# A new sequence for the work of layer one in a two-layer graph kernel on eight cores

## The chip, the cores and the metric

One Trainium2 chip. The kernel runs on 8 cores; core b works on batch element b, and the cores exchange nothing. The time is the device time of the slowest core in microseconds. Each core has TensorE (PE; its weight loads PEld), VectorE (DVE), ScalarE (ACT), GpSimd (POOL) and SyncE (SP), which here only issues loads and stores.

## The reference

For each of 8 graphs of 2048 nodes with 64 features, `adj` is a dense 2048 x 2048 array in f32:

```python
# layer one
Ws = 0.5 * (W + W^T)                      # W is adj
K  = Ws * sigmoid(U @ U.T)                # U: 2048 x 16
d  = rsqrt(max(K.sum(-1), 1e-12))
x  = layernorm(x + w_scale * (K * d[:,None] * d[None,:]) @ x)
# layer two
A  = adj + I
x  = layernorm(x + (A @ x) / A.sum(2))
```

## The kernel before, in words

Rows and columns are cut into 16 blocks of 128, four blocks make a chunk of 512 columns. The blocks are taken in nine groups, (0), (1), (2,3), (4,5) ... (14,15), numbered 0 to 8. Only the upper triangle of the symmetric K is computed. A *tile* (g, c) is the adjacency of group g against chunk c, rows and columns, loaded by one or several DMAs from SyncE in a fixed sequence; a *strip* is one row block against one chunk. There are 40 strips, numbered along the tiles: strip12 and 13 belong to tile (2,2), strip20 and 21 to (3,3), strip28 and 29 to (5,2), strip36 and 37 to (7,3), strip38 and 39 to (8,3).

The steps of layer one, by the names in the tables:

- move and stat (L778): U is split in bf16 parts and turned on TensorE; VectorE copies the result to SBUF.
- strip n: TensorE transposes the strip's column blocks into a PSUM bank (L541), one transpose for a block; VectorE adds the row blocks (L759). Strips 30, 31, 34 and 35 are not transposed: they are loaded both ways, `in_w`, and VectorE adds them in SBUF.
- gate n: one TensorE multiply for the logits (L550), ScalarE's sigmoid (L650; L645 for the four loaded strips, which stays in PSUM).
- k n: VectorE multiplies both and accumulates the row sum (L771). For a loaded strip it thereby frees the gate's bank, for another the strip's bank.
- turn g.h: TensorE transposes the finished blocks of group g against those of h (L576), ScalarE copies them and sums (L671). own g is the one block inside a group (L569, L661).
- degree g (L783) on VectorE, z g on GpSimd (L886, L888, L893): the factor d of a group and x scaled by it. degree g waits for the k's and for the copies that belong to the group.
- diagonal m on GpSimd adds the identity to a diagonal block for layer two (L899).
- prod m.p: z of block m times two chunks of K (pair p), in two multiplies side by side on column halves of TensorE (L558); each f32 multiply shows as two records, so a prod as four.
- y, then center, scale and first: layer one's layer norm. layer, out, norm, last, second: layer two (L600) and its layer norm.

Six PSUM banks are handed out in a ring, in the sequence in which move, stat, strip, gate, turn and own stand in TensorE's table: a step takes the bank of the sixth step before it and waits until that one's reader is done (`pe_bank_free`). Every engine runs its own table from left to right and waits by semaphores. The tables are written out in the kernel (`PE_ORDER`, `ACT_ORDER`, `DVE_ORDER`, `POOL_ORDER`); a step that must wait holds all behind it on its engine. SyncE's sequence comes from the list of loads and is not in a table.

Of the kernel before, what the change touches and what calls it, by code (L numbers as in the profile page):

```python
# [166 lines left out]
def straight_slot(m, c):  # L167
# [22 lines left out]


PE_ORDER = """
    move0 stat0 move1 move2 move3 gate0 strip0 gate1 gate2 gate3 gate4 gate5 stat1 gate6 turn0.2 stat2 strip1
    gate7 gate8 strip2 gate9 gate10 gate11 gate12 strip3 gate13 strip4 gate14 gate15 strip5 turn1.2 gate16
    turn0.1 strip6 stat3 prod0.1 strip7 gate17 strip8 prod0.0 strip9 turn0.8 gate18 turn0.3 own2 gate19 strip10
    strip11 gate20 prod1.1 gate21 turn1.7 turn0.4 turn0.5 gate22 strip12 gate23 turn1.8 turn0.6 strip13 gate24
    turn0.7 strip14 strip15 turn1.5 turn1.6 gate25 gate26 prod1.0 gate27 turn1.3 turn1.4 strip16 gate28 gate29
    strip17 prod3.0 prod2.0 turn2.3 strip18 strip19 turn3.4 prod3.1 turn2.4 strip20 own3 strip21 prod2.1 turn2.7
    turn2.6 strip22 turn2.5 turn2.8 strip23 strip24 strip25 own4 prod4.1 prod5.1 strip26 turn3.7 turn3.6 turn3.8
    strip27 prod4.0 turn3.5 strip28 strip29 gate30 gate31 prod5.0 prod7.1 prod7.0 prod6.1 prod6.0 gate32 own5  # L200
    turn4.5 strip32 turn4.6 strip33 gate33 turn5.8 turn4.8 turn5.7 turn5.6 own6 gate34 gate35 prod9.1 prod9.0
    prod8.0 prod8.1 gate36 gate37 gate38 strip36 turn4.7 turn6.7 strip37 turn6.8 strip38 strip39 own7 prod11.1
    prod10.1 turn7.8 gate39 own8 prod11.0 prod13.0 prod10.0 prod12.0 prod15.0 prod14.0 prod15.1 y0 prod14.1
    prod13.1 prod12.1 layer0.0 layer1.0 y1 layer2.0 layer3.0 layer0.1 layer1.1 layer4.0 layer5.0 layer2.1
    layer6.0 layer7.0 layer8.0 layer9.0 layer10.0 layer11.0 layer12.0 layer13.0 layer14.0 layer15.0 layer3.1
    layer4.1 layer5.1 out0 layer6.1 layer7.1 layer8.1 layer9.1 layer10.1 layer11.1 layer12.1 layer13.1 layer14.1
    layer15.1 layer0.2 layer1.2 layer2.2 layer3.2 out1 layer4.2 layer5.2 layer6.2 layer7.2 layer8.2 layer9.2
    layer10.2 layer11.2 layer12.2 layer13.2 layer14.2 layer15.2 layer0.3 layer1.3 layer2.3 layer3.3 layer4.3
    layer5.3 out2 layer6.3 layer7.3 layer8.3 layer9.3 layer10.3 layer11.3 layer12.3 layer13.3 layer14.3
    layer15.3 out3  # L210
"""
ACT_ORDER = """
    stack1 gate0 gate1 gate2 gate3 gate4 gate5 gate6 turn0.2 gate7 gate8 gate9 gate10 gate11 gate12 gate13
    gate14 gate15 turn1.2 gate16 turn0.1 gate17 turn0.8 gate18 turn0.3 own2 gate19 gate20 gate21 turn1.7 turn0.4
    turn0.5 gate22 gate23 turn1.8 turn0.6 gate24 turn0.7 turn1.5 turn1.6 gate25 gate26 gate27 turn1.3 turn1.4
    gate28 gate29 turn2.3 turn3.4 turn2.4 own3 turn2.7 turn2.6 turn2.5 turn2.8 own4 turn3.7 turn3.6 turn3.8
    turn3.5 gate30 gate31 gate32 own5 turn4.5 turn4.6 gate33 turn5.8 turn4.8 turn5.7 turn5.6 own6 gate34 gate35
    gate36 gate37 gate38 turn4.7 turn6.7 turn6.8 own7 turn7.8 gate39 own8 y0 y1 out0 out1 out2 out3 store0
"""
DVE_ORDER = """  # L220
    move0 stat0 move1 move2 strip0 move3 k0 stat1 strip1 stat2 k1 strip2 k2 strip3 k3 strip4 degree0 k4 strip5
    k5 strip6 stat3 k6 strip7 strip8 k7 k8 degree1 strip9 k9 strip10 strip11 k10 k11 strip12 k12 strip13 k13
    strip14 strip15 k14 k15 degree2 strip16 strip17 k16 k17 strip18 strip19 k18 k19 strip20 strip21 k20 k21
    degree3 strip22 k22 strip23 k23 strip24 strip25 k24 k25 strip26 k26 strip27 k27 degree4 strip28 strip29 k28
    k29 strip30 strip31 k30 k31 strip32 degree5 k32 strip33 k33 strip34 strip35 k34 k35 degree6 strip36 k36
    strip37 strip38 k37 k38 degree7 strip39 k39 degree8 center0 scale0 center1 center2 scale1 center3 scale2
    center4 scale3 center5 scale4 center6 scale5 center7 scale6 scale7 norm0 norm1 last0 last1 norm2 norm3 last2
    last3
"""
POOL_ORDER = """  # L230
    diagonal0 diagonal1 z0 diagonal2 z1 diagonal3 z2 diagonal4 diagonal5 z3 diagonal6 diagonal7 z4 diagonal8
    diagonal9 diagonal10 z5 diagonal11 z6 diagonal12 diagonal13 diagonal14 z7 diagonal15 z8 ones0 first0 first1
    first2 first3 first4 first5 first6 first7 second0 second1 second2 second3
"""

# [776 lines left out]
```

## Time and profile before

| | before |
|---|---|
| time, median of 3 runs | 119.57 us (119.55 to 119.67) |
| profiled execution, its own time | 119.8 us |
| its span, slowest core (core 0) | 118.1 us |
| spans of the other cores | 116.7 to 118.0 us |
| PE busy | 106.3 us (90%), 790 instructions |
| DVE busy | 81.8 us (69%) |
| ACT busy | 51.5 us (44%) |
| POOL busy | 29.8 us (25%) |
| loads `v_sb<-in_v` | 19 MB in all read, until about 65 us |

Busy time is that of instructions; a busy TensorE overlaps one matmul's end with the next one's start, so its work is better read from the distance between starts. "idle before <-releaser" names what ended a wait. Each time counts from the span's start on its core.

### The profile page before, as it was taken

What the parts mean: (1) busy time and instruction counts of PE and PEld (TensorE: products, weight loads), DVE (VectorE), ACT (ScalarE), POOL (GpSimd) and SP (SyncE); (2) the same over time, 40 slices, a digit from 0 to 9 for tenths busy, and PEclk for the clock granted to TensorE, in tenths of its full rate; (3) what the DMA queues carried; (4) which work ended last, traced back from release to release, by engine and by line L of the source; (5) the groups of instructions that cost most, each with busy time, mean ns of one, the idle gap of its engine ahead of it and who ended that gap; (6) DMA issues with size and microseconds to landing.
All of it is one profiled execution on the core that took longest, in us unless ns stands there. A gap on an engine that the chain in (4) does not pass through costs nothing.

```text
span 118.1 us, 2386 instructions; the slowest of 8 cores (116.7 to 118.1 us)
## 1 busy us (share of the span) xinstructions
PE 106.3 (90%) x790; PEld 64.5 (55%) x790; DVE 81.8 (69%) x298; ACT 51.5 (44%) x212; POOL 29.8 (25%) x62
## 2 busy tenths in 40 slices
PE   5967886999999999999989999999999999999910
PEld 4853554455744658563464473333566666679700
DVE  1898899966967779877395592217999102989871
ACT  5637996197992749275189594022000002010000
POOL 2001005150034006006035265402544100053121
PEclk9999999999999999999999999999999999999995
DMA  2999899999999999999982003100000000000301
GB/s 54 174 268 283 279 346 299 350 326 312 328 283 328 320 338 353 301 299 325 339 296 89 0 0 115 65 0 6 0 0 3 6 0 0 0 0 6 133 0 44
DMA packets 8220, 19.68 MB, mean 167 GB/s; under 512 B 1040, under 2 KB 2320, under 8 KB 8208
## 3 DMA queue, kind: packets, MB, share of 16 engines
q1 hardware_dynamic: 8064, 19.47, 52.2%
q8 instruction: 6, 0.10, 0.3%
q10 hardware_dynamic: 144, 0.07, 0.2%
q14 instruction: 6, 0.05, 0.1%
HBM read 19.01 MB, written 0.52 MB: 165 GB/s over the span
## 4 chain that ended last, share of the span: by engine, by line
PE 53%; SPq 17%; DMA 16%; DVE 5%; issue 4%; POOL 2%; POOLq 1%; ACT 0%
PE acc L558 19%; PE acc L600 18%; DMA v_sb<-in_v 16%; SPq L941 16%; PE banks L576 7%; PE banks L541 5%; POOL rstd L913 2%; PE banks L550 2%; PE banks L587 1%; SPq L950 1%; PE banks L610 1%; DVE k_sb L846 1%; PE banks L600 1%; POOLq L318 1%; DVE k_sb L843 1%
## 5 line engine op out<-in xcount | busy, mean ns | idle before, releaser
L558 PE MATMUL acc<-k_sb,z_sb 128*64 128x512 f32 x128 | 30.6, 603 | 0.1
L671 ACT ACTIVATE k_sb<-banks 128x256 f32<-128x256 f32 (+1 forms) x71 | 23.5, 357 | 9.5 <-PE banks L576 9.4
L759 DVE TENSOR_TENSOR banks<-v_sb,banks 128x512 f32<-128x512 f32 (+3 forms) x36 | 21.1, 604 | 7.9 <-PE banks L541 7.6
L650 ACT ACTIVATE k_sb<-banks 128x512 f32<-128x512 f32 (+3 forms) x36 | 17.6, 539 | 12.6 <-PE banks L550 10.3
L771 DVE SCALAR_TENSOR_TENSOR k_sb<-banks,k_sb 128x512 f32<-128x512 f32 (+3 forms) x36 | 20.8, 597 | 2.8 <-ACT k_sb L650 2.4
L600 PE MATMUL acc<-v_sb,u_both 128*64 128x256 f32 (+1 forms) x184 | 21.3, 389 | 0.0
L541 PE MATMUL banks<-ident,v_sb 128*128 128x128 f32 x120 | 18.3, 277 | 0.3
L576 PE MATMUL banks<-ident,k_sb 128*128 128x128 f32 x113 | 16.9, 278 | 1.6 <-DVE k_sb L771 1.6
L600 PEld LDWEIGHTS acc<-v_sb,u_both 128*64 128x64 f32 x184 | 13.0, 137 | 7.6 <-issue 0.9
L576 PEld LDWEIGHTS banks<-ident,k_sb 128*128 128x128 f32 x113 | 12.6, 140 | 7.4 <-DVE k_sb L771 2.8
L541 PEld LDWEIGHTS banks<-ident,v_sb 128*128 128x128 f32 x120 | 13.7, 140 | 5.0 <-issue 2.5
L671 ACT ACTIVATION_READ_ACCUMULATOR k_sb<-banks 128x1 f32 x71 | 15.8, 224 | 0.0
L558 PEld LDWEIGHTS acc<-k_sb,z_sb 128*64 128x64 f32 x128 | 7.9, 136 | 13.6 <-issue 11.0
L899 POOL TENSOR_TENSOR v_sb<-v_sb,ident 128x128 f32<-128x128 f32 x16 | 7.7, 487 | 26.1 <-DVE banks L759 26.0
L550 PE MATMUL banks<-u_both 128*128 128x512 bf16 (+3 forms) x40 | 12.2, 350 | 2.3 <-DVE u_both L778 1.7
L684 ACT ACTIVATE k_sb<-acc 128x512 f32<-128x512 f32 (+1 forms) x2 | 1.0, 490 | 21.0 <-PE acc L600 21.0
L913 POOL TENSOR_TENSOR rstd<-var,minus_half 128x2 f32<-128x2 f32 (+2 forms) x4 | 4.5, 1129 | 19.2 <-DVE var L851 19.2
L886 POOL TENSOR_SCALAR d_sb<-deg 128x2 f32<-128x2 f32 (+1 forms) x9 | 2.0, 220 | 27.2 <-DVE deg L783 27.2
L907 POOL TENSOR_TENSOR rstd<-var,minus_half 128x2 f32<-128x2 f32 x8 | 5.6, 697 | 10.7 <-DVE var L810 10.7
L550 PEld LDWEIGHTS banks<-u_both 128*128 128x128 bf16 x40 | 3.7, 99 | 7.6 <-DVE u_both L778 2.7
L600 PE MATMUL banks<-v_sb,u_both 128*64 128x128 f32 x128 | 7.6, 274 | 0.0
L600 PEld LDWEIGHTS banks<-v_sb,u_both 128*64 128x64 f32 x128 | 7.0, 137 | 0.4 <-issue 0.2
(61 smaller groups left out, 94.7 us busy)
## 6 DMA issues: line engine op xcount, KB each, us to landing
v_sb<-in_v SPq DMA_DIRECT2D x21, 512.0 KB, 16.5
v_sb<-in_v SPq DMA_DIRECT2D x20, 256.0 KB, 8.0
k_sb<-in_w SPq DMA_DIRECT2D x2, 512.0 KB, 17.8
k_sb<-in_x SPq DMA_DIRECT2D x1, 512.0 KB, 3.2
v_sb<-in_v SPq DMA_DIRECT2D x2, 128.0 KB, 6.0
z_sb<-in_x SPq DMA_DIRECT2D x2, 128.0 KB, 11.2
z_sb<-in_x SPq DMA_DIRECT2D x1, 256.0 KB, 19.5
out_x<-k_sb SPq DMA_DIRECT2D x1, 256.0 KB, 2.1
```

Source lines behind the costliest of these rows:

```text
L541: t = pe.transpose(bank[:, q * P:(q + 1) * P], v_block(strip_first(m, c) + q, m), ident[:, :])
L550: pe.matmul(bank_of("gate", (s,))[:, 0:width], u_stat[:, m * P:(m + 1) * P], u_move[:, first * P:first * P + width], start=True, stop=True ...
L558: mm = pe.matmul(acc[C * h:C * (h + 1), pair, :], z_sb[:, place(m), :], k_row(m, 2 * pair + h), start=(m == 0), stop=True, skip_group_chec ...
L576: t = pe.transpose(bank[:, at:at + P], block_of_k(r, q), ident[:, :])
L600: mm = pe.matmul(y2_bank[n][C * h:C * (h + 1), at:at + (end - q) * P], z1[:, place(m), 0:C], v_two(m, q + h * G, end + h * G), start=(m == ...
L650: act.activation(strip(m, c), bank, ACT.Sigmoid).then_inc(gate_ready, 1)
L671: act.activation(dst, src, ACT.Copy, accum_out=row_parts[:, place(q), turned_slot(g):turned_slot(g) + 1]).then_inc(kt_kept, 1)
L759: v.tensor_tensor(out, rows, other, ALU.add).then_inc(s_ready, 1)
L771: v.scalar_tensor_tensor(out=dst, in0=both, scalar=0.5, in1=factor, op0=ALU.mult, op1=ALU.mult, accum_out=row_parts[:, place(m), slot:slot ...
L899: g.tensor_tensor(block, block, ident[:, :], ALU.add).then_inc(diag_added, 1)
L913: g.tensor_tensor(of_piece(rstd, piece), of_piece(var, piece), of_piece(minus_half, piece), ALU.pow).then_inc(rstd2_ready, 1)
L941: sp.dma_start(dst, src).then_inc(tile_in[t], 16)
```

## The change

Four tables of step names are written anew for layer one; each holds the same names as before. Nothing else differs: the loads, the sizes, the functions, layer two. The tables shift `kernel.py` by one line, so L541 of before is L542 of after, and so on. As an example of the diff, two lines of TensorE's table and the VectorE and GpSimd changes:

```diff
-    strip17 prod3.0 prod2.0 turn2.3 strip18 strip19 turn3.4 prod3.1 turn2.4 strip20 own3 strip21 prod2.1 turn2.7
+    prod3.0 prod2.0 prod3.1 strip18 turn2.4 turn3.4 strip19 turn2.3 turn1.3 gate29 strip20 strip21 prod2.1 own3
...
-    move0 stat0 move1 move2 strip0 move3 k0 stat1 strip1 stat2 k1 strip2 k2 strip3 k3 strip4 degree0 k4 strip5
+    move0 stat0 move3 move1 move2 strip0 strip1 k0 k1 stat1 strip2 k2 strip3 k3 strip4 degree0 k4 stat2 strip5
...
-    diagonal9 diagonal10 z5 diagonal11 z6 diagonal12 diagonal13 diagonal14 z7 diagonal15 z8 ones0 first0 first1
+    diagonal9 z5 diagonal10 diagonal11 z6 diagonal12 diagonal13 diagonal14 z7 diagonal15 z8 ones0 first0 first1
```

TensorE around strip20 (tile (3,3)), before; L558 are products (x2 is one prod), L541 strips, L576 turns, L569 own3:

```order
L558 MATMUL acc<-k_sb,z_sb 64x512 x4
L576 MATMUL banks<-ident,k_sb 128x128 x4
L541 MATMUL banks<-ident,v_sb 128x128 x8
L576 MATMUL banks<-ident,k_sb 128x128 x4
L558 MATMUL acc<-k_sb,z_sb 64x512 x2
L576 MATMUL banks<-ident,k_sb 128x128 x4
L541 MATMUL banks<-ident,v_sb 128x128 x4
L569 MATMUL banks<-ident,k_sb 128x128
L541 MATMUL banks<-ident,v_sb 128x128 x4
L558 MATMUL acc<-k_sb,z_sb 64x512 x2
```

and in the new kernel, from the same products on:

```order
L559 MATMUL acc<-k_sb,z_sb 64x512 x6
L542 MATMUL banks<-ident,v_sb 128x128 x4
L577 MATMUL banks<-ident,k_sb 128x128 x8
L542 MATMUL banks<-ident,v_sb 128x128 x4
L577 MATMUL banks<-ident,k_sb 128x128 x6
L551 MATMUL banks<-u_both 128x384
L542 MATMUL banks<-ident,v_sb 128x128 x8
L559 MATMUL acc<-k_sb,z_sb 64x512 x2
L570 MATMUL banks<-ident,k_sb 128x128
L577 MATMUL banks<-ident,k_sb 128x128 x8
```

prod3.1 has joined the two products ahead of strip18, turn1.3 (the last two of the row of six) and gate29 stand just ahead of strip20, and own3 follows prod2.1.

TensorE behind strip28 and strip29, from gate30 and gate31 (L550) to own6 (L569, the second one), before:

```order
L550 MATMUL banks<-u_both 128x512 x2
L558 MATMUL acc<-k_sb,z_sb 64x512 x10
L550 MATMUL banks<-u_both 128x256
L569 MATMUL banks<-ident,k_sb 128x128
L576 MATMUL banks<-ident,k_sb 128x128 x4
L541 MATMUL banks<-ident,v_sb 128x128 x2
L576 MATMUL banks<-ident,k_sb 128x128 x4
L541 MATMUL banks<-ident,v_sb 128x128
L550 MATMUL banks<-u_both 128x128
L576 MATMUL banks<-ident,k_sb 128x128 x16
L569 MATMUL banks<-ident,k_sb 128x128
```

and in the new kernel:

```order
L551 MATMUL banks<-u_both 128x512
L559 MATMUL acc<-k_sb,z_sb 64x512 x4
L577 MATMUL banks<-ident,k_sb 128x128 x8
L551 MATMUL banks<-u_both 128x512
L559 MATMUL acc<-k_sb,z_sb 64x512 x4
L570 MATMUL banks<-ident,k_sb 128x128
L551 MATMUL banks<-u_both 128x256
L577 MATMUL banks<-ident,k_sb 128x128 x4
L551 MATMUL banks<-u_both 128x128
L542 MATMUL banks<-ident,v_sb 128x128 x3
L577 MATMUL banks<-ident,k_sb 128x128 x12
L570 MATMUL banks<-ident,k_sb 128x128
```

Here the row of five products has become two groups of two, prod5.0 having gone to prod4.0 ahead of strip28; between the groups stand turn4.7 and turn4.5 (x8) and gate31. turn4.6 is the L576 row of four behind the 128x256 gate (gate32). strip32 and strip33 come after it in one row of three, and turn5.8 has left the row of four turns that stood ahead of own6.

Toward the end, TensorE from gate38 (L550, 128x256) and strip36 (L541, x4) to the long row of products, before:

```order
L550 MATMUL banks<-u_both 128x256
L541 MATMUL banks<-ident,v_sb 128x128 x4
L576 MATMUL banks<-ident,k_sb 128x128 x8
L541 MATMUL banks<-ident,v_sb 128x128 x3
L576 MATMUL banks<-ident,k_sb 128x128 x4
L541 MATMUL banks<-ident,v_sb 128x128 x3
L569 MATMUL banks<-ident,k_sb 128x128
L558 MATMUL acc<-k_sb,z_sb 64x512 x4
L576 MATMUL banks<-ident,k_sb 128x128 x4
L550 MATMUL banks<-u_both 128x128
L569 MATMUL banks<-ident,k_sb 128x128
L558 MATMUL acc<-k_sb,z_sb 64x512 x14
```

and in the new kernel, from strip36 on:

```order
L542 MATMUL banks<-ident,v_sb 128x128 x4
L577 MATMUL banks<-ident,k_sb 128x128 x8
L542 MATMUL banks<-ident,v_sb 128x128 x5
L577 MATMUL banks<-ident,k_sb 128x128 x4
L551 MATMUL banks<-u_both 128x256
L570 MATMUL banks<-ident,k_sb 128x128
L559 MATMUL acc<-k_sb,z_sb 64x512 x4
L551 MATMUL banks<-u_both 128x128
L577 MATMUL banks<-ident,k_sb 128x128 x4
L542 MATMUL banks<-ident,v_sb 128x128
L570 MATMUL banks<-ident,k_sb 128x128
L559 MATMUL acc<-k_sb,z_sb 64x512 x16
```

prod8.0 has come from a group ahead of these rows and is one of the eight products of the last row (x14 has become x16), strip39 stands behind turn7.8, and gate38 has moved from ahead of strip36 to just ahead of own7, and prod10.1 from prod11.1 to the last row, prod11.0 having taken its place.

## Rows read from the trace of the kernel before

**Rows 1.** The cores view: span and mean granted clock of cores 0 and 2.
```profile
core 0: 118.1 us, clock 0.987
...
core 2: 118.0 us, clock 0.986
```

**Rows 2.** The page's slices of the span, TensorE, core 0.
```profile
PE   5967886999999999999989999999999999999910
```

**Rows 3.** TensorE in time, core 0: start us, us, engine, line, operation, count, idle.
```profile
40.79 0.66 PE L576 MATMUL banks<-ident,k_sb 128*128 128x128 f32 x4
...
41.54 0.66 PE L541 MATMUL banks<-ident,v_sb 128*128 128x128 f32 x4
...
42.14 0.60 PE L541 MATMUL banks<-ident,v_sb 128*128 128x128 f32 x4
...
42.67 1.08 PE L558 MATMUL acc<-k_sb,z_sb 128*64 128x512 f32 x4
...
43.68 1.09 PE L576 MATMUL banks<-ident,k_sb 128*128 128x128 f32 x8
...
49.25 1.47 PE L576 MATMUL banks<-ident,k_sb 128*128 128x128 f32 x12
...
50.56 0.60 PE L541 MATMUL banks<-ident,v_sb 128*128 128x128 f32 x4
...
59.05 0.38 PE L541 MATMUL banks<-ident,v_sb 128*128 128x128 f32 x2
...
59.88 0.66 PE L576 MATMUL banks<-ident,k_sb 128*128 128x128 f32 x4 [0.45 <-DVE k_sb L771]
...
60.49 0.33 PE L541 MATMUL banks<-ident,v_sb 128*128 128x128 f32 x1
...
72.41 6.23 PE L558 MATMUL acc<-k_sb,z_sb 128*64 128x512 f32 x28
...
81.78 1.03 PE L600 MATMUL acc<-v_sb,u_both 128*64 128x512 f32 x4
```

**Rows 4.** The chain that ended last, core 0: start us, us, what.
```profile
22.28 19.21 DMA v_sb<-in_v
```

**Rows 5.** VectorE in time, core 0.
```profile
57.93 1.29 DVE L759 TENSOR_TENSOR k_sb<-v_sb,k_sb 128x512 f32<-128x512 f32 x2 [2.33 <-DMA k_sb<-in_w]
...
59.74 0.08 DVE L771 DVE_READ_ACCUMULATOR k_sb<-k_sb,banks 128x1 f32 x1
```

**Rows 6.** TensorE in time, core 2.
```profile
25.56 1.09 PE L541 MATMUL banks<-ident,v_sb 128*128 128x128 f32 x8 [1.11 <-DMA v_sb<-in_v]
...
42.23 0.60 PE L541 MATMUL banks<-ident,v_sb 128*128 128x128 f32 x4
...
59.85 0.61 PE L576 MATMUL banks<-ident,k_sb 128*128 128x128 f32 x4
...
60.41 0.33 PE L541 MATMUL banks<-ident,v_sb 128*128 128x128 f32 x1
...
81.70 1.03 PE L600 MATMUL acc<-v_sb,u_both 128*64 128x512 f32 x4
```

**Rows 7.** Line 941 on core 2, 22.8 to 23.0 us: tile (3,3)'s last load.
```profile
L941 SPq DMA_DIRECT2D v_sb<-in_v x1: 1276/1276/1276, 22.7 to 22.7; - x1
...
DMA to landing us min/median/max: 19.3/19.3/19.3
```

**Rows 8.** GpSimd in time, core 0: the last operation of z7 and z8.
```profile
72.33 0.40 POOL L893 TENSOR_TENSOR z_sb<-z_sb,d_sb 128x128 f32<-128x128 f32 x1
...
75.21 0.40 POOL L893 TENSOR_TENSOR z_sb<-z_sb,d_sb 128x128 f32<-128x128 f32 x1
```

**Rows 9.** ScalarE in time, core 0: turn5.8, turn4.8, gate34 with gate35.
```profile
61.46 0.40 ACT L671 ACTIVATE k_sb<-banks 128x256 f32<-128x256 f32 x1
...
62.18 0.41 ACT L671 ACTIVATE k_sb<-banks 128x256 f32<-128x256 f32 x1
...
64.57 1.16 ACT L645 ACTIVATE banks<-banks 128x512 f32<-128x512 f32 x2
```

More of the change, by code:

```diff
@@ L192 @@
 PE_ORDER = """
[L193 to L197, printed above, removed]
@@ L198 @@
-    strip17 prod3.0 prod2.0 turn2.3 strip18 strip19 turn3.4 prod3.1 turn2.4 strip20 own3 strip21 prod2.1 turn2.7
[L199 to L207, printed above, removed]
@@ L208 @@
-    layer10.2 layer11.2 layer12.2 layer13.2 layer14.2 layer15.2 layer0.3 layer1.3 layer2.3 layer3.3 layer4.3
-    layer5.3 out2 layer6.3 layer7.3 layer8.3 layer9.3 layer10.3 layer11.3 layer12.3 layer13.3 layer14.3
+    move0 stat0 move3 move1 gate0 move2 strip0 strip1 gate1 gate2 gate3 stat1 strip2 gate4 gate5 gate6 gate7
+    strip3 gate8 gate9 gate10 strip4 turn0.2 gate11 stat2 strip5 stat3 gate12 turn0.1 strip6 gate13 prod0.0
+    gate14 strip7 gate15 strip8 gate16 turn0.4 gate17 prod0.1 strip9 turn0.5 gate18 gate19 turn0.7 gate20
@@ new lines @@
+    strip10 strip11 turn1.2 prod1.1 gate21 turn1.8 strip12 gate22 gate23 gate24 strip13 gate25 gate26 turn0.8
+    strip14 strip15 own2 prod1.0 gate27 turn1.5 turn1.6 turn1.7 gate28 turn1.4 turn0.3 strip16 strip17 turn0.6
+    prod3.0 prod2.0 prod3.1 strip18 turn2.4 turn3.4 strip19 turn2.3 turn1.3 gate29 strip20 strip21 prod2.1 own3
+    turn2.8 turn2.7 strip22 turn2.5 strip23 turn2.6 strip24 own4 strip25 prod4.1 prod5.1 strip26 turn3.8 strip27
+    prod5.0 prod4.0 turn3.7 turn3.6 turn3.5 strip28 strip29 gate30 prod6.1 prod7.1 turn4.7 turn4.5 gate31
@@ new lines @@
+    prod6.0 prod7.0 own5 gate32 turn4.6 gate33 strip32 strip33 turn4.8 turn5.6 turn5.7 own6 gate34 gate35 gate36
+    prod8.1 prod9.0 prod9.1 gate37 strip36 turn5.8 turn6.8 strip37 strip38 turn6.7 gate38 own7 prod11.1 prod11.0
+    gate39 turn7.8 strip39 own8 prod10.1 prod13.0 prod12.0 prod10.0 prod15.0 prod14.0 prod8.0 prod13.1 y0
+    prod15.1 prod14.1 prod12.1 layer0.0 layer1.0 y1 layer2.0 layer3.0 layer0.1 layer1.1 layer4.0 layer5.0
+    layer2.1 layer6.0 layer7.0 layer8.0 layer9.0 layer10.0 layer11.0 layer12.0 layer13.0 layer14.0 layer15.0
@@ L210 @@
+    layer3.1 layer4.1 layer5.1 out0 layer6.1 layer7.1 layer8.1 layer9.1 layer10.1 layer11.1 layer12.1 layer13.1
+    layer14.1 layer15.1 layer0.2 layer1.2 layer2.2 layer3.2 out1 layer4.2 layer5.2 layer6.2 layer7.2 layer8.2
+    layer9.2 layer10.2 layer11.2 layer12.2 layer13.2 layer14.2 layer15.2 layer0.3 layer1.3 layer2.3 layer3.3
+    layer4.3 layer5.3 out2 layer6.3 layer7.3 layer8.3 layer9.3 layer10.3 layer11.3 layer12.3 layer13.3 layer14.3
     layer15.3 out3
@@ L212 @@
 ACT_ORDER = """
[L213 to L217, printed above, removed]
@@ L218 @@
-    gate36 gate37 gate38 turn4.7 turn6.7 turn6.8 own7 turn7.8 gate39 own8 y0 y1 out0 out1 out2 out3 store0
+    stack1 gate0 gate1 gate2 gate3 gate4 gate5 gate6 gate7 gate8 gate9 gate10 turn0.2 gate11 gate12 turn0.1
+    gate13 gate14 gate15 gate16 turn0.4 gate17 turn0.5 gate18 gate19 turn0.7 gate20 turn1.2 gate21 turn1.8
+    gate22 gate23 gate24 gate25 gate26 turn0.8 own2 gate27 turn1.5 turn1.6 turn1.7 turn1.4 turn0.3 turn0.6
+    gate28 turn2.4 turn3.4 turn2.3 turn1.3 gate29 own3 turn2.8 turn2.7 turn2.5 turn2.6 own4 turn3.8 turn3.7
@@ L219 @@
+    turn3.6 turn3.5 gate30 turn4.7 turn4.5 gate31 own5 gate32 turn4.6 gate33 turn4.8 turn5.6 turn5.7 own6 gate34
+    gate35 gate36 gate37 turn5.8 turn6.8 turn6.7 gate38 own7 gate39 turn7.8 own8 y0 y1 out0 out1 out2 out3
+    store0
 """
 DVE_ORDER = """
-    move0 stat0 move1 move2 strip0 move3 k0 stat1 strip1 stat2 k1 strip2 k2 strip3 k3 strip4 degree0 k4 strip5
-    k5 strip6 stat3 k6 strip7 strip8 k7 k8 degree1 strip9 k9 strip10 strip11 k10 k11 strip12 k12 strip13 k13
-    strip14 strip15 k14 k15 degree2 strip16 strip17 k16 k17 strip18 strip19 k18 k19 strip20 strip21 k20 k21
+    move0 stat0 move3 move1 move2 strip0 strip1 k0 k1 stat1 strip2 k2 strip3 k3 strip4 degree0 k4 stat2 strip5
@@ L224 @@
+    stat3 k5 strip6 k6 strip7 strip8 k7 k8 degree1 strip9 k9 strip10 strip11 k10 k11 strip12 k12 strip13 k13
+    strip14 strip15 k14 k15 degree2 strip16 strip17 k16 k17 strip18 k18 strip19 k19 strip20 strip21 k20 k21
     degree3 strip22 k22 strip23 k23 strip24 strip25 k24 k25 strip26 k26 strip27 k27 degree4 strip28 strip29 k28
-    k29 strip30 strip31 k30 k31 strip32 degree5 k32 strip33 k33 strip34 strip35 k34 k35 degree6 strip36 k36
+    k29 strip30 strip31 k30 k31 degree5 strip32 strip33 k32 k33 strip34 strip35 k34 k35 degree6 strip36 k36
```

## The prediction

> **What bounds the kernel now.** I read the cores first, then TensorE's instructions in time, then whoever released it where it stood. The slowest core takes 118.1 us of the profiled 119.8 us, so 1.7 us lie outside the span; core 2 is 0.1 us behind it [rows 1]. The median of the runs shown, 119.57 us, is 0.2 us under the profiled one; the sum is made against the profiled spans and its difference put on the median. After 65 us TensorE never stands [rows 2] (a digit is 2.95 us, 9 is 90% or more), and from the first multiply of layer two, at 81.78 us, nothing in the order of any engine is changed. So the question is when layer two can begin, and a shift there is a shift of the end.
>
> Before that, TensorE's sum of work is the same in both kernels: same instructions, other sequence. Only three things can differ: how long it stands, which landing or queue holds it last, and how often it switches between transposes and products. The switch has a price. Four transposes inside a row of twelve take (50.56 - 49.25)/3 = 0.437 us; the four ahead of a product take 42.67 - 42.14 = 0.53. A product alone takes 43.68 - 42.67 = 1.01, while the seven from 72.41 on take 6.23 less a tail of 0.07 (the single one's 1.08 less 1.01), 6.16, and (6.16 - 0.15)/7 = 0.858 each. A group of products thus costs 0.15 + 0.09 = 0.24 us beside its work [rows 3].
>
> Where is TensorE held? The last load of tile (3,3) is under way from 22.28 for 19.21 us, to 41.49 [rows 4], and strip20 begins at 41.54 [rows 3]. The second place is turn4.6. strip32 ahead of it began at 59.05 and has two transposes, so TensorE was free at 59.27 and stood until 59.88. It takes the PSUM bank that gate30 held, which VectorE empties with k30. VectorE began strip30 at 57.93 because its rows landed late, and read out k30 at 59.74 [rows 5]. Then strip33, which needs k31's bank, began at 60.49: 0.61 after turn4.6 instead of 0.44, so 0.17 more. Core 2 is another case: it stood 1.11 us for a landing at 25.56 and reached strip20 at 42.23, where the last load had landed at 22.7 + 19.3 = 42.0 [rows 6, 7]. It had no idle time at turn4.6, but strip33 came 0.56 after it, 0.12 too many [rows 6].
>
> **The change, part by part.** *Ahead of strip20.* The set of steps ahead of strip20 on TensorE is the same in both orders. In the new one turn1.2, turn0.8, own2, turn0.3, turn1.7, gate29 and turn1.3 come later, turn0.4, turn0.7 and turn1.8 earlier, and strip1 to strip8 stand 0.6 to 1.9 us of TensorE's work earlier. prod3.1 joins prod3.0 and prod2.0, so there are five groups of products instead of six: -0.24. VectorE takes strip1 and k0 ahead of stat1 and puts stat2 off. All this is worth something only if the landing at strip20 does not swallow it. On core 0 TensorE was held at strip20 already, so nothing: 0, and the bound above is the 0.3 us of cover (turn2.4, 0.44 us of work from 40.79, left it free at 41.23 [rows 3]) before anything late ahead of strip20 shows. On core 2 it was not held; a start follows a landing by 0.05 (41.49 to 41.54) and the sum of rounded figures may be 0.05 low, so I take 42.10 as the earliest start: -0.13. If the wait at 25.56 leaves it no sooner there, 0.
>
> *Behind strip20.* The row of five products from prod5.0 to prod6.0 is cut: prod5.0 goes to prod4.0, ahead of strip28, and prod6.1 and 7.1 are parted from 6.0 and 7.0 by turn4.7, turn4.5 and gate31. prod11.1 and 11.0 join, prod10.1 joins the last row. In all there are nine groups behind strip20 instead of eight: +0.24.
>
> *At turn4.6 (core 0).* From strip20 to turn4.6 the new order has one more group (+0.24), turn4.7 too (+0.44) and strip32 no more (-0.22): free at 59.27 + 0.46 = 59.73. k30's chain (landing, strip30, strip31, k30) is unchanged, so turn4.6 begins at 59.88 again and 0.15 us of standing is left. Behind it lie 0.44 - 0.22 = 0.22 us less work, in four groups of products as before. strip33 comes after turn4.6, gate33 and strip32, past k31: its 0.17 goes. Core 0: -0.22 - 0.17 = -0.39.
>
> *Core 2.* -0.13 at strip20, +0.24 for the group, -0.12 as strip33 no longer waits: -0.01. Without the first, +0.12.
>
> *Tail.* prod8.0 moves from its group to the end of the pair-0 products and strip39 behind prod11.0. Hence prod11.1 stands 0.97 us of work earlier, and prod13.0 and prod15.0 0.86 us earlier. They need z7 and z8, which ended at 72.33 + 0.40 = 72.73 and 75.21 + 0.40 = 75.61 [rows 8]; they are now wanted at 73.32 (72.41 + 0.91) - 0.86 - 0.39 = 72.07 and, three products on, 75.90 - 1.25 = 74.65. Degree7 waits for own7's copy in ScalarE's queue. There a turn of four blocks takes 62.18 - 61.46 = 0.72, one block a third of it, and two gates 1.16 [rows 9]. At 61.46 the new queue begins turn4.8 where the old one begins turn5.8; with two turns more, own6 and four gates it is at 61.46 + 2.16 + 0.25 + 2.32 = 66.2. TensorE has 6.3 us of work between turn4.6 and turn5.8 (20 transposes, four gates, a group of three products, turn4.6 itself), so turn5.8 starts at 66.2 and its copy at about 66.9. Three turns, gate38 and own7 bring 66.9 + 2.16 + 0.3 + 0.3 = 69.7. A reduce and z7's three operations take some 1.9 (an estimate from z8's last operation of 0.40 and the distances to it): about 71.6, 0.4 us ahead of its use. For z8, own8's copy ends near 72.2, z8 near 74.1, 0.5 ahead. Cost 0; if the copies come as late as before, 0.7 to 0.9. Earlier z5 (it goes ahead of diagonal10 on GpSimd) and the end of VectorE's work gain nothing of their own. y0 keeps its cover: three products are behind it in both.
>
> *Sum.* Core 0 -0.39, core 2 -0.01 (to +0.12). The time is that of the slowest core, and in the profiled execution it would be core 2's, 118.0 against 118.1: -0.1. Where core 2's landing of tile (3,3) is ordinary, it is -0.39. I take -0.15, near the row of the core that would end last: 119.57 - 0.15 = 119.42 us.
>
> **Rivals.**
> B, *both holds give way*: the slowest core of a run is one held at turn4.6, as core 0. -0.39: 119.18. For it: core 0 is the slowest and its -0.39 is counted from rows. Against: core 2 is only 0.1 us behind.
>
> C, *the tail's products outrun their factors* (slower): prod13.0 and prod15.0 come 1.25 us earlier than before, and z7 and z8 hang on the ScalarE queue of eleven copies and gates. The cover is 0.4 and 0.5 us by my count; from 0.6 us of lateness on it costs more than the gain. If the two come as they did before, 72.73 - 72.07 = 0.66 and 75.61 - 74.65 = 0.96, the later of which alone stands: -0.39 + 0.96 = +0.57 on core 0. In full that is 120.14; with a third of it made good by the earlier strips, which I take, +0.38: 119.95. Against it: strip36 to strip38 move up too, by 0.97 to 1.4 us of work, and with them k36 to k38.
>
> D, *no effect*: the slowest core's late landing and the extra group eat everything: 119.57.
>
> E, *clock*: on core 0 the new order reaches strip12 about 1.1 us ahead of its landing and stands there. Should the granted clock fall to its lower level, 1.2 GHz, the next microseconds of work would run at half speed; 2 us of work would cost 2 more, 0.3 of it covered, so 121. In the trace such a stand, 1.11 us on core 2 at 25.56, left core 2's mean granted clock at 0.986 beside 0.987 of core 0, which had no such stand [rows 1, 6]. The Trainium skill, in "TensorE: Matmul & The Clock Gate", Part 1, says that throttled is the default state and that activity releases it, which is the rule that would speak against an order that stands longer in one piece. By that rule E comes true if the stand lasts; the trace shows that 1.11 us did not do it.
>
> **How the numbers follow.** Forecast (core-2-like limit, -0.3 to +0.05, 119.27 to 119.62): 0.48. B 0.24. C 0.18. D 0.08. E 0.02. About 0.24 us, 0.2% of the time, is what a measurement can tell from no change. Faster by more than that: all of B and 0.18 of the forecast, 0.42. Within: 0.28 of the forecast and D, 0.36. Slower: C, E and 0.02, 0.22. The range reaches from B with some more landing luck, 119.05, to short of C's full price, 119.90.
>
> **What would show it.** Per core: core 0's layer two begins near 81.39 instead of 81.78, and core 2's near 81.69 as before. Strip20 begins within 0.1 us of its landing on both. turn4.6 on core 0 stands under 0.3 us, and strip33 follows without a wait. Products behind strip20 come in nine groups. No idle time at prod13.0 and prod15.0. Wrong if TensorE reaches strip20 later than its landing by 0.3, if ScalarE's copies hold TensorE between 60 and 70 us, or if another core becomes the slowest.

## The result and the profile after

| | before | changed |
|---|---|---|
| time, median of 20 runs each | 119.48 us | 119.19 us |
| ratio, 95% interval | | 0.9957 (0.9937 to 0.9977) |
| profiled execution, slowest core's span | 118.1 us (core 0) | 117.4 us (core 4) |
| first multiply of layer two, over the cores | 80.44 to 81.78 us | 79.44 to 81.09 us |
| PE busy | 106.3 us (90%) | 104.4 us (89%) |

The ratio is 0.43% or 0.51 us faster; the forecast had -0.15 us. The medians of the table lie only 0.29 us apart; in the repeat further down (a_again) they are 119.53 and 119.13, 0.40 apart. The ratio leaves out one run of the changed kernel, 121.20 us, in which some cores had a lower granted clock than the others. The cores view of the changed kernel (span, granted clock), four of its eight rows:

```profile
core 0: 116.8 us, clock 0.986
...
core 2: 116.7 us, clock 0.996
...
core 4: 117.4 us, clock 0.986
core 5: 115.7 us, clock 0.989
```

Cores 0 and 2, the slowest before [rows 1], are 1.3 us shorter, more than any hold that the prediction priced. TensorE's slices on the page of the changed kernel (core 4), and the granted clock:

```profile
PE   5938679989699999999999999999999999999910
...
PEclk9999999999999999999999999999999999999995
```

The slices from 23.5 and from 29.3 us have 8 and 6 where 9 stood before [rows 2]: TensorE stands *more* ahead of 31 us, and yet the end is earlier. That is the first hint. From layer two's first multiply to the end it is 36.3 us in both kernels (118.07 - 81.78 and 117.39 - 81.09), as the prediction said.

**Where the time came from.** The way to layer two is cut at prod3.0, a step that both orders have in the same place. I read it on all eight cores, since core 0 alone had misled me. TensorE in time on core 1 before: strip12, strip14 with strip15, prod3.0:

```profile
27.80 0.61 PE L541 MATMUL banks<-ident,v_sb 128*128 128x128 f32 x4
...
30.27 1.04 PE L541 MATMUL banks<-ident,v_sb 128*128 128x128 f32 x8
...
35.75 1.51 PE L558 MATMUL acc<-k_sb,z_sb 128*64 128x512 f32 x6
```

The same three steps on core 1 of the changed kernel:

```profile
26.40 0.60 PE L542 MATMUL banks<-ident,v_sb 128*128 128x128 f32 x4
...
29.71 1.09 PE L542 MATMUL banks<-ident,v_sb 128*128 128x128 f32 x8 [0.51 <-DMA v_sb<-in_v]
...
34.90 1.51 PE L559 MATMUL acc<-k_sb,z_sb 128*64 128x512 f32 x6
```

Before, no landing holds these steps on core 1. Tile (2,2) had landed at 26.58 and strip12 began 1.22 us later, tile (2,3) at 29.77 and strip14 0.50 later (landings are the trace's own for each load). Over the cores strip12 began 0.21 to 1.26 us after its landing. From strip0 to prod3.0 seven of the eight cores took 27.36 to 27.43 us whatever had landed when; only core 2, held 1.11 us by a landing [rows 6], took 28.41. It was the old sequence that took that time. VectorE shows the same on core 1 before, standing for transposes that TensorE got to late:

```profile
25.11 1.29 DVE L759 TENSOR_TENSOR banks<-v_sb,banks 128x512 f32<-128x512 f32 x2 [0.88 <-PE banks L541]
...
28.51 0.70 DVE L759 TENSOR_TENSOR banks<-v_sb,banks 128x512 f32<-128x512 f32 x1 [0.89 <-PE banks L541]
```

In the changed kernel strip14 begins 0.04 to 0.05 us after tile (2,3)'s landing on every one of the eight cores, and prod3.0 5.18 to 5.20 us after strip14, again on all eight. The front is now paced by the loads. By the load views, TensorE stood for tile loads on one core before, 1.1 us, and on all eight in the changed kernel, 9.0 us in sum. The load view of core 1 (line 942, window 15.5 to 15.6 us, tile (2,3)'s last load) says who waits for it:

```profile
L942 SPq DMA_DIRECT2D v_sb<-in_v x1: 607/607/607, 15.5 to 15.5; - x1
...
  PE banks L542: 0.5, 1
...
DMA to landing us min/median/max: 14.1/14.1/14.1
```

Behind prod3.0 the picture turns round:

| us, by core 0 to 7 | before | changed |
|---|---|---|
| prod3.0 begins, mean | 36.12 | 35.28 |
| prod3.0 to layer two | 45.76 44.81 44.74 44.65 44.64 44.65 45.34 44.66 | 45.16 44.98 44.99 44.98 44.98 44.98 44.99 44.99 |

The undisturbed distance is 0.33 us *longer* (0.11 of it up to strip20, 0.22 behind it, where the ninth group is), but nearly no core exceeds it, where before cores 0 and 6 did by 1.1 and 0.7 us. On the mean core: 0.84 us gained ahead of prod3.0, 0.10 lost behind. That is 0.74 us for these two executions; over all runs the mean core gained 0.41 to 0.53 us (table below), so some of the 0.74 is luck of the landings. TensorE on core 0 of the changed kernel, with strip20 and 21, turn4.6, strip33 after gate33, the last row of pair-0 products, layer two:

```profile
40.80 1.09 PE L542 MATMUL banks<-ident,v_sb 128*128 128x128 f32 x8
...
59.05 0.60 PE L577 MATMUL banks<-ident,k_sb 128*128 128x128 f32 x4
59.49 0.22 PE L551 MATMUL banks<-u_both 128*128 128x128 bf16 x1
59.54 0.50 PE L542 MATMUL banks<-ident,v_sb 128*128 128x128 f32 x3
...
70.24 7.09 PE L559 MATMUL acc<-k_sb,z_sb 128*64 128x512 f32 x32
...
80.47 1.03 PE L601 MATMUL acc<-v_sb,u_both 128*64 128x512 f32 x4
```

Where [rows 3] had 59.88 with an idle time of 0.45 and strip33 0.61 later, turn4.6 stands no more and the strips follow at their own pace.

### The profile page after: what moved, and what is told of

Read it like the earlier page. It is cut to its first block, busy times and chain, and to the rows that moved or that the text cites. A ratio compares the mean times of both kernels' runs of the same rounds, so it can differ in the third digit from the quotient of the medians.

```text
span 117.4 us, 2383 instructions; the slowest of 8 cores (115.7 to 117.4 us)
## 1 busy us (share of the span) xinstructions
PE 104.4 (89%) x790; PEld 64.2 (55%) x790; DVE 81.8 (70%) x298; ACT 51.6 (44%) x212; POOL 30.3 (26%) x62
## 4 chain that ended last, share of the span: by engine, by line
PE 61%; DMA 12%; SPq 12%; DVE 6%; issue 4%; POOL 2%; POOLq 1%; DVEq 0%
PE acc L559 22%; PE acc L601 18%; DMA v_sb<-in_v 12%; SPq L942 11%; PE banks L577 9%; PE banks L542 7%; PE banks L551 2%; POOL rstd L914 2%; PE banks L588 1%; PE banks L611 1%; PE banks L570 1%; DVE k_sb L847 1%; PE banks L601 1%; DVE k_sb L772 1%; POOLq L319 1%
## 5 line engine op out<-in xcount | busy, mean ns | idle before, releaser
L542 PE MATMUL banks<-ident,v_sb 128*128 128x128 f32 x120 | 17.9, 275 | 2.0 <-DVE k_sb L772 1.1
L542 PEld LDWEIGHTS banks<-ident,v_sb 128*128 128x128 f32 x120 | 13.7, 140 | 5.9 <-issue 3.0
L577 PE MATMUL banks<-ident,k_sb 128*128 128x128 f32 x113 | 16.4, 274 | 0.0
L577 PEld LDWEIGHTS banks<-ident,k_sb 128*128 128x128 f32 x113 | 13.1, 141 | 2.3 <-issue 1.6
```

The source lines that it names most:

```text
L542: t = pe.transpose(bank[:, q * P:(q + 1) * P], v_block(strip_first(m, c) + q, m), ident[:, :])
L577: t = pe.transpose(bank[:, at:at + P], block_of_k(r, q), ident[:, :])
```

## The experiments

Eleven kernels in three batches, each with its own runs of the kernel before. Two figures are read besides the ratio: the span of the *mean* core and that of the *slowest* core, averaged over the runs that the ratio uses (10 to 35; half intervals 0.05 to 0.13 us for the mean core, 0.11 to 0.32 for the slowest).

| kernel | front | back | ratio (95%) | mean core | slowest |
|---|---|---|---|---|---|
| before, three batches | old | old | | 117.22 to 117.27 | 117.85 to 117.97 |
| changed | new | new | 0.9957 (0.9937, 0.9977) | 116.74 | 117.43 |
| a_again | new | new | 0.9963 (0.9932, 0.9995) | 116.81 | 117.51 |
| e_early | new | old | 0.9999 (0.9965, 1.0034) | 117.07 | 118.01 |
| e_late | old | new | 1.0019 (0.9993, 1.0045) | 117.46 | 118.13 |
| e_mid | new from strip9 | old | 1.0014 (0.9982, 1.0046) | 117.21 | 118.01 |
| e_front | new to strip9 | old | 0.9991 (0.9954, 1.0027) | 116.91 | 117.81 |
| e_seam | new | old, own3 later | 1.0000 (0.9963, 1.0037) | 116.91 | 117.96 |
| e_k30 | new | as e_seam, k30 earlier | 1.0019 (0.9996, 1.0042) | 116.84 | 118.10 |
| g_merge | new | new, eight groups | 1.0016 (0.9987, 1.0045) | 117.33 | 118.15 |
| a_k30 | new | new, k30 earlier | 0.9977 (0.9950, 1.0003) | 116.86 | 117.69 |
| d_before | old | old, more to load | 1.0024 (0.9998, 1.0049) | 117.41 | 118.14 |
| d_after | new | new, more to load | 1.0013 (0.9981, 1.0045) | 117.29 | 118.16 |

### One half at a time

The front is all ahead of strip20. Edit of e_early against the changed kernel, TensorE's table at the joint; VectorE, ScalarE and GpSimd take the old order behind it likewise:

```diff
- strip20 strip21 prod2.1 own3 turn2.8 turn2.7 strip22 ...   (new)
+ strip20 own3 strip21 prod2.1 turn2.7 turn2.6 strip22 ...   (old to the end)
```

> The new order ahead of strip20 on all engines, the old one behind it. Theory 1 (the gain is made ahead of prod3.0, where the old order was held by itself and not by a landing; behind strip20 the new order costs 0.33 us for a ninth group of products): prod3.0 begins 5.2 us after the last landing of tile (2,3), the way from prod3.0 to layer two is 44.65 us on cores that nothing holds, and the time falls by 0.5 to 0.8 us against before. Theory 2 (the gain is the hold at turn4.6 and strip33 that goes): this kernel keeps that hold, so 0 to -0.15 us.

e_late is the reverse (old tables up to strip20, new behind it).

> The old order ahead of strip20, the new one behind it. Theory 1: strip0 to prod3.0 stays at 27.4 us on every core, prod3.0 to layer two is 44.98 us on every core, and the time is 0 to 0.3 us above before. Theory 2: -0.3 to -0.5 us against before, on the cores where k30 came late.

Measured: neither half is faster, and the two together are; Theory 1's 0.5 to 0.8 us for e_early did not come. e_late costs the mean core 0.23 us; its distance from prod3.0 to layer two is 44.86 on seven cores and 44.91 on one, against 44.65 of an undisturbed core before: +0.21, the price of the ninth group, and no hold anywhere behind prod3.0. Its old front again took 27.38 us from strip0 to prod3.0 on six cores; the other two, with late landings, took 28.11 and 28.38. e_early reaches prod3.0 like the changed kernel but needs 45.23 from there (45.53 on one core). On core 1 of e_early (TensorE, the step is strip21):

```profile
41.38 0.66 PE L542 MATMUL banks<-ident,v_sb 128*128 128x128 f32 x4 [0.26 <-DVE k_sb L772]
```

Strip20 to strip28 takes 11.48 us there against 11.00. own3, ahead of strip21, takes the ring's next bank, and the one left for strip21 is still being emptied by VectorE. That is a flaw of my joint, not of either order.

The front was cut once more. e_front has the new order up to strip9 and the old from there, e_mid the old up to strip9, the new from there to strip20 and the old behind. One step has to change its place with another in each:

```diff
- strip11 turn1.2 prod1.1     (new middle)        - turn1.7 turn0.4 turn0.5     (old middle)
+ strip11 turn0.4 prod1.1     (e_mid)             + turn1.7 turn1.2 turn0.5     (e_front)
```

> The new order up to strip9, the old one behind it (turn1.2 stands where the old order has turn0.4). Theory 1a: strip9 comes 0 to 0.9 us earlier, the way from strip9 to prod3.0 stays 12.9 us, so prod3.0 comes as much earlier on cores with early landings, and the time falls by less than in the kernel that has the middle part alone: 0 to -0.4. Theory 1b: the whole gain, -0.5.

> The old order up to strip9 and behind strip20; only between them the new one (turn0.4 stands where the new order has turn1.2). Theory 1a (own2, turn0.3, turn0.8, turn1.7 and gate22 ahead of strip12 held the old order): strip9 14.48 us after strip0 as before, strip12 3.9 instead of 4.9 us after strip9 unless its landing is later, prod3.0 0.6 to 0.9 us earlier than 27.4 after strip0, time -0.3 to -0.7. Theory 1b (the start is what counts: VectorE's waits ahead of k5): no more than 0.1 us.

e_front lowers the mean core by 0.32 us, and on two of its eight profiled cores the old back half stands (45.39 and 45.62 against 44.65). e_mid gives nothing on the mean core, but carries the flawed joint (45.23 to 45.42), 0.48 us, so that, by this estimate, the middle is worth about as much as the first part. The distance from strip0 to prod3.0 says the same: e_mid needs 26.48 to 26.54 us on six cores, e_front 26.09 to 26.87 on all eight, against 27.38. The old sequence thus lost time in both parts, as Theory 1a had it; which of its steps held the others was not taken further. In both kernels the slowest core stays within its interval of before.

### The joint mended, the ninth group taken out, the changed kernel again

```diff
- strip20 own3 strip21 prod2.1        (e_early)
+ strip20 strip21 prod2.1 own3        (e_seam)
```

> The new order up to strip20 and the old one behind it, as in the earlier run of that kind, but with strip21 and prod2.1 ahead of own3 (own3 behind them, as in the changed kernel). In the earlier run TensorE stood at strip21 for the bank that k19 frees, and strip20 to strip28 took 11.48 us instead of 11.00 on every core. If that seam alone made the half change worthless, the stand goes: 11.0 us, prod3.0 to layer two 44.75 us on cores whose tile (5,2) lands before strip28 needs it. Theory H (the old back half meets the late landings once the front is earlier): on cores whose tile (5,2) lands later than 11.0 us after strip20, strip28 or turn4.6 stands and the distance is 45.3 to 45.7, so the slowest core gains less than the mean one: mean core 0.5 us under that of the kernel before, slowest 0.2 to 0.4, ratio 0.996 to 0.999. Rival S (seam alone): the slowest gains as the mean does, ratio 0.994 to 0.996, and the new back half would be worth nothing or less.

```diff
- gate30 prod6.1 prod7.1 turn4.7 turn4.5 gate31 prod6.0 prod7.0    (changed)
+ gate30 gate31 prod6.1 prod7.1 prod6.0 prod7.0 turn4.7 turn4.5    (g_merge)
```

> The changed kernel with gate31 moved ahead of prod6.1 and the two turns (4.7, 4.5) behind prod7.0, so that the products of blocks 6 and 7 are one group instead of two (eight groups behind strip20). If the ninth group is what makes the way behind prod3.0 longer (44.98 us against 44.65), it goes back to 44.74 +-0.06 on every core and the time falls 0.2 us below that of the changed kernel (ratio to the kernel before near 0.994). Rival: the bank of gate31 now comes round to gate33 and that of gate30 to turn4.6 with less time for VectorE's k30 and k31, so the 0.24 us come back as a stand of TensorE there: distance 44.9 to 45.3, time as the changed kernel's or up to 0.3 above.

> The changed kernel as it is, beside the kernel before and two variants of it. All theories: ratio to the kernel before 0.994 to 0.998 (119.0 to 119.3 us beside 119.5). Theory R (rigid old front): the front is paced by landings, so that on each core prod3.0 begins 5.2 us after strip14 and strip14 within 0.1 us of tile (2,3)'s landing; from prod3.0 to layer two 44.98 us on nearly every core, without a hold at strip28 or turn4.6 even where tile (5,2) lands after 51.6 us. Rival L (luck of the one profile): these two distances scatter as in the kernel before (44.65 to 45.76).

e_seam shows what the new back half is for. The stand at strip21 is gone (strip20 to strip28 10.99 to 11.00 us on six cores), the mean core is 0.31 us shorter than before, and the slowest is no shorter: 117.96 against 117.85. Rival S falls. Half of the profiled cores are disturbed, with distances of 45.60, 45.17, 45.14 and 45.22 against 44.76. On cores 2 and 6 part of it is tile landings at strip20, strip26 and strip28 (0.34, 0.30 and 0.24 us longer than on the other cores); turn4.6 comes late on cores 3 and 4 (0.27 and 0.24 us) and strip33 on cores 2 to 6 (0.10 to 0.17 us each). On core 4 of e_seam, TensorE at turn4.6 and strip33:

```profile
58.51 0.66 PE L577 MATMUL banks<-ident,k_sb 128*128 128x128 f32 x4
59.12 0.33 PE L542 MATMUL banks<-ident,v_sb 128*128 128x128 f32 x1
```

and VectorE there, strip30 with 31 and the read-out of k30:

```profile
56.55 1.29 DVE L760 TENSOR_TENSOR k_sb<-v_sb,k_sb 128x512 f32<-128x512 f32 x2 [1.95 <-DMA k_sb<-in_w]
...
58.37 0.08 DVE L772 DVE_READ_ACCUMULATOR k_sb<-k_sb,banks 128x1 f32 x1
```

That is [rows 3, 5] over again. Core 4 of the kernel before did not stand there, though its tile (5,2) landed at 51.37 us as this one's did and its strip30 began at 56.39; but it came to turn4.6 at 58.80. The rows of strip30 land when the loads bring them, the new front brings TensorE to turn4.6 sooner, and the gain is spent waiting for k30's bank (0.24 us) and k31's (0.17 us). Theory H holds in its mechanism but not in its sizes: it had the mean core 0.5 us shorter and the slowest 0.2 to 0.4. The new back half reaches turn4.6 23.57 us after prod3.0 instead of 22.89, and strip33, which takes gate31's bank in both, 24.28 instead of 23.33. Its cost is 0.2 us on an undisturbed core; with the new front it takes 0.5 us off the slowest one (117.96 +-0.30 to 117.43 +-0.11 and 117.51 +-0.19).

g_merge misses the 44.74 us, and its rival's 44.9 to 45.3 too: no core is under 45.45, and it loses. An added stand at turn4.6, which the rival named, came on cores 0 and 2 only; strip33 comes some 0.4 us late on the other six. With the two turns behind the products, the copies come one after another. TensorE on core 1 of g_merge at strip32 and strip33:

```profile
59.00 0.41 PE L542 MATMUL banks<-ident,v_sb 128*128 128x128 f32 x2
59.64 0.33 PE L542 MATMUL banks<-ident,v_sb 128*128 128x128 f32 x1 [0.23 <-ACT k_sb L672]
```

and ScalarE there, its first copy of turn4.7 and its copy of own5:

```profile
58.01 0.39 ACT L672 ACTIVATE k_sb<-banks 128x256 f32<-128x256 f32 x1 [2.96 <-PE banks L577]
...
59.46 0.30 ACT L662 ACTIVATE k_sb<-banks 128x128 f32<-128x128 f32 x1
```

The first copy of turn4.7 on core 1 of the changed kernel:

```profile
55.78 0.38 ACT L672 ACTIVATE k_sb<-banks 128x256 f32<-128x256 f32 x1 [1.52 <-PE banks L577]
```

ScalarE stood 2.96 us while the four products ran and then had turn4.7, turn4.5, own5 and turn4.6 at once, 0.72 us a turn against TensorE's 0.44. In the changed kernel it has copied the first two turns by the time the second pair of products is under way. The ninth group is therefore no waste: it spreads the copies. A single group with both turns ahead of it was not tried. The Trainium skill, "Perfetto Trace Analysis", Optimizing Tensor Performance, asks that independent matmul groups rotate through the PSUM banks, so that emptying one overlaps the next group's work. The trace agrees, and the run adds that the rotation of six banks does so only while the emptying engine gets time between the groups.

a_again repeats the result. Seven cores have 44.97 to 44.99; core 1 has 45.78, with 0.39 us of standing ahead of turn4.6, 0.28 behind turn2.6 and the rest in small pieces. So the hold that Theory R had excluded came on one core of eight, where tile (5,2) landed at 52.33 us. Rival L falls all the same: strip14 begins 0.04 us after its landing and prod3.0 5.2 us later on every core. The back half is robust, not immune.

### More to load, and k30 earlier

Edit of d_before and d_after, one load of 128 KB into a spare buffer behind the load of tile (2,0):

```diff
+                if n == 17:
+                    sp.dma_start(pad[:, :], v_in[0:P * 256].rearrange("(p m) -> p m", p=P)).then_inc(pad_in, 16)
```

> The kernel before with one load more than it needs: 128 KB (128 rows of 1 KB) of the adjacency into a spare buffer, issued behind the load of tile (2,0), so that tile (2,1) and all behind it land later (by the 256 KB that a half tile takes 0.9 us for, about 0.45 us). Theory R (rigid old front: TensorE and VectorE pace it, tiles (2,1) to (2,3) land 0.2 to 1.2 us ahead of their strips): most cores take it up, strip0 to prod3.0 stays 27.4 us on them, and only cores whose landings were late already move; mean core 0.1 to 0.3 us longer (the later tiles, (3,3) and the rows of strip30, hold some cores more), median 119.7 to 119.9. Rival L (the front of both kernels waits for landings alike): mean core 0.45 longer, as in the changed kernel.

> The changed kernel with the same 128 KB more to load behind tile (2,0). Theory R: its strips 12 and 14 begin 0.05 us after their tile's landing, so prod3.0 moves by the whole delay, about 0.45 us, on every core; distance from prod3.0 to layer two stays 44.98; mean core 0.4 to 0.5 us over that of the changed kernel (116.75), median about 119.6; the advantage over the kernel with the same extra load falls from 0.45 us to 0.1 to 0.25. Rival L: the advantage stays at 0.4 to 0.5 us, since both move alike.

Theory R's numbers for the mean core come out: that of the kernel before gets 0.14 us longer (117.27 to 117.41), that of the changed kernel 0.5 (116.74 and 116.81 to 117.29). The advantage of 0.45 us shrinks to 0.12, and on the slowest core nothing is left of it (118.14 and 118.16; d_after's median is 119.90, where about 119.6 was expected). The old front had slack towards the loads, the new one has used it up. The slack was not as wide as expected: in d_before four cores kept the 27.4 us from strip0 to prod3.0, where "most" were expected, and four took 27.76 to 28.26. The load view of core 3 (line 944 of d_after, all of tile loads) lists who waited for them:

```profile
L944 SPq DMA_DIRECT2D v_sb<-in_v x45: 420/647/3907, 1.2 to 47.5; - x45
...
  PEld banks L544: 5.1, 9
  PE banks L544: 1.3, 3
```

That of d_before lists nobody on cores 3, 6 and 7. On core 0 (line 943) it has:

```profile
  PEld banks L543: 3.5, 5
  PE banks L543: 1.1, 2
```

Over the eight cores TensorE stood 3.2 us for tile loads in d_before and 16.0 us in d_after.

```diff
- strip30 strip31 k30 k31
+ strip30 k30 strip31 k31        (VectorE; e_k30 from e_seam, a_k30 from the changed kernel)
```

> As the kernel with the new order up to strip20, the old behind it and own3 behind prod2.1, and on VectorE k30 ahead of strip31 instead of behind it. Theory H (turn4.6 waits for the bank that k30 frees, and that for the in_w rows of strip30): k30 is done 0.6 us earlier against the rows' landing, so where turn4.6 and strip33 stood (up to 0.4 us, distance prod3.0 to layer two 45.1 to 45.2) they stand no more; distance 44.76 on cores where strip28 does not stand for tile (5,2); slowest core 0.2 to 0.4 us below that of the kernel without the swap (117.96), median 119.1 to 119.4. Rival (strip28's landing or VectorE's own lateness makes those stands): no change, median 119.5.

> The changed kernel with k30 ahead of strip31 on VectorE. Theory H: the changed kernel reaches turn4.6 0.68 us later after prod3.0 than the old order, so it has stood there seldom (one core of 16 profiled, 0.38 us), and the swap brings little: ratio within 0.1% of the changed kernel's, 119.0 to 119.2 us, no stand at turn4.6 on any core. Rival: VectorE pays for the swap (each sum now waits for the result before it), strip33 or gate33 stands for k31, 0.1 to 0.2 us slower.

e_k30 misses: the slowest core stays at 118.10. turn4.6 indeed stands no more, but the next step does. TensorE on core 1 of e_k30, turn4.6 and strip33:

```profile
59.84 0.60 PE L577 MATMUL banks<-ident,k_sb 128*128 128x128 f32 x4
60.84 0.33 PE L542 MATMUL banks<-ident,v_sb 128*128 128x128 f32 x1 [0.40 <-DVE k_sb L772]
```

and VectorE there, strip30 and the read-out of k31:

```profile
58.03 0.69 DVE L760 TENSOR_TENSOR k_sb<-v_sb,k_sb 128x512 f32<-128x512 f32 x1 [1.86 <-DMA k_sb<-in_w]
...
60.70 0.08 DVE L772 DVE_READ_ACCUMULATOR k_sb<-k_sb,banks 128x1 f32 x1
```

From the start of strip30 to the end of k31 it is 2.75 us (2.51 on e_seam's core 4, so the swap is not free), and strip33 wants k31's bank 0.44 us after turn4.6. Moving k30 moved the stand by one step. What helps is to reach both banks later, which is what the changed kernel does. a_k30 has no stand at turn4.6, as expected (distance 44.97 to 45.00 on all cores), but it is no better than the changed kernel: 119.37 us, where 119.0 to 119.2 were expected. Its ratio overlaps both that kernel's and 1. No version that I tried beats the changed kernel.

## Why the prediction was wrong

- *What bounds the kernel*: that a shift of layer two's start is a shift of the end was right (36.3 us in both). That the loads hold TensorE at strip20 was true of core 0 alone (5.52 us from prod3.0 to strip20, 5.27 on the seven others), and turn4.6 was late on cores 0 and 6 of that one execution.
- *Ahead of strip20* is the step that failed. It was put at 0 on core 0 and -0.13 us on core 2, since their tile (3,3) landed at 41.49 and 42.0. But tile (3,3) landed between 38.58 and 42.05 over the eight cores of that execution, and on core 1 strip20 began 2.44 us, on core 3 1.54 us after it. On core 1 of the kernel before, the tile's last load (line 941, window 21 to 21.1 us) and strip20 on TensorE:

```profile
L941 SPq DMA_DIRECT2D v_sb<-in_v x1: 671/671/671, 21.0 to 21.0; - x1
...
DMA to landing us min/median/max: 17.6/17.6/17.6
```

```profile
41.02 0.60 PE L541 MATMUL banks<-ident,v_sb 128*128 128x128 f32 x4
```

  In the two other profiled executions with the old front, e_late and d_before, no core of 16 began strip20 within 0.25 us of its landing. In the changed kernel's profile only core 0 does. What the new order removes is the waiting inside a sequence that took 27.4 us whatever landed when. That is worth 0.84 us at prod3.0 on the mean core of these two executions, down to where tile (2,3)'s landing sets a new floor. The slowest core of a run is a draw of landings; a core with late ones is slow in either kernel, so it should not have been taken as the measure of what others gain.
- *Behind strip20*, the ninth group at +0.24 us: right, +0.21 in e_late and +0.22 in the changed kernel.
- *At turn4.6*: mechanism right. The stand and strip33's wait went. The price of -0.39 was for one core; in e_seam, where the front alone is changed, strip33 was late on five cores of eight and turn4.6 on two, against three and two before. That link between front and back was missing: I priced the holds at the old arrival times.
- *Core 2*: expected near 81.69, it began layer two at 80.45; its tile (3,3) landed at 40.19 us, not at 42.05. Core 0 began it at 80.47, not near 81.39, and core 4 became the slowest, which the prediction had named as a sign of being wrong.
- *Tail*: right. No idle time in the row from 70.24 on. GpSimd on core 0 of the changed kernel, last operations of z7 and z8:

```profile
70.45 0.40 POOL L894 TENSOR_TENSOR z_sb<-z_sb,d_sb 128x128 f32<-128x128 f32 x1
...
72.74 0.40 POOL L894 TENSOR_TENSOR z_sb<-z_sb,d_sb 128x128 f32<-128x128 f32 x1
```

  z7 is done at 70.85 and prod13.0 wants it at 71.15; z8 at 73.14, wanted at 73.72: 0.3 and 0.6 us in time where 0.4 and 0.5 were counted. Rival C did not come.
- *Rival E*, the clock: TensorE stands more ahead of 31 us, and the granted clock stays full. Core 4 of the changed kernel, the stretch view (us, busy us of PE, PEld, DVE, ACT, POOL, PEclk, DMA share, GB/s):

```profile
22.00:31.00 9.00, 7.55 (x46) 4.12 (x46) 6.94 (x21) 7.78 (x34) 1.97 (x5) 1.00 0.99 311
```

  1.45 us without a matmul in 9, and a clock of 1.00, the 2.4 GHz level. The rule of the Trainium skill, "TensorE: Matmul & The Clock Gate", Part 1, that activity has to release the throttle, speaks of a danger that this trace does not show at such gaps. The stand of 1.1 us in one piece that rival E wanted ahead of strip12 on core 0 did not come: the longest from 8 us on was 0.85 us, at 17.06. So that case stays untried.
- *Sum and slowest core*: -0.15 against -0.51. Rival B's time, 119.18, was the measured one, for another reason than B gave, and so by luck: e_late takes the holds behind strip20 away and leaves the old front, and its slowest core is no shorter (118.13 against 117.97). Both halves are needed.

## What to carry to other kernels

Where the cores of one execution differ by more than the effect, cut the program at a step that all have, and compare the distances between cuts over all cores: a distance that is the same on every core is paid to the instruction order, one that follows the landings is paid to the loads. When an order gets a region to start sooner, price the holds behind it at the new arrival times, and judge by the slowest core as well as the mean. A small constant cost can pay for itself: the ninth group costs 0.2 us and spreads ScalarE's copies, and without it (g_merge against a_again) the mean core was 0.5 us and the slowest 0.6 us longer.

## What the runs showed of the hardware

The landing of one and the same load scatters by 3.5 us over the cores of one execution (tile (3,3), 38.58 to 42.05 us in the kernel before, issued at 21.0 to 22.7; 39.38 to 40.76 in the changed one). Eight cores whose work is the same ended 1.4 and 1.7 us apart in these two executions. In the changed kernel that is the scatter of the landing that paces it: tile (2,3) landed between 29.23 and 30.87 us.

The same VectorE operation has two prices. VectorE on core 1 of the changed kernel, the adds of strips 30 and 31 and those of strips 34 and 35:

```profile
55.00 1.29 DVE L760 TENSOR_TENSOR k_sb<-v_sb,k_sb 128x512 f32<-128x512 f32 x2
...
61.13 1.56 DVE L760 TENSOR_TENSOR k_sb<-v_sb,k_sb 128x512 f32<-128x512 f32 x2 [0.50 <-DMA k_sb<-in_w]
```

and GpSimd there, two diagonals beside the latter and one alone:

```profile
60.80 1.34 POOL L900 TENSOR_TENSOR v_sb<-v_sb,ident 128x128 f32<-128x128 f32 x2
...
70.23 0.46 POOL L900 TENSOR_TENSOR v_sb<-v_sb,ident 128x128 f32<-128x128 f32 x1
```

Beside each other the two adds take 1.56 instead of 1.29 us and the two diagonals 1.34 instead of some 0.9. The Trainium skill, "SBUF — State Buffer", Who interferes with whom, says that GpSimd's port pair is VectorE's second one and is locked for one of them at a time; this trace agrees, at 0.27 us for a pair of adds with both inputs in SBUF.
